# A language model's embedding stage: the last step of eight tiles runs as two steps of four, with a gather semaphore of their own and key copies woven between their sums

## The chip, the cores and the metric

The kernel runs on one core of a Trainium2 chip. The metric is the device time of one execution in microseconds (us). A core has five engines that run side by side and meet through semaphores: TensorE (PE; its weight loads are listed as PEld), VectorE (DVE), ScalarE (ACT), GpSimd (POOL) and SyncE (SP).

## The reference, cut to what matters

The model has an embedding and two layers. Only the embedding and the first half of the first attention matter here. A sequence is 256 tokens, there are 64 of them. Each token position has three hashed n-grams (of 2, 3 and 4 tokens), and each hash picks a row of 64 numbers out of a table of 125,000 rows. The three rows are added and divided by four; the result is normalised over its 64 numbers twice (once as the residual's norm, once inside attention), scaled by gamma and shifted by beta, and multiplied by the query and key weights. The attention is over sequences: its logits sum over all 256 positions.

```python
for n in (2, 3, 4):
    idx = _ngram_hash(byte_ids, n)
    out = out + jnp.pad(tables[n][idx], ((0, 0), (n - 1, 0), (0, 0)))
h = out / 4
...
mn = (m - mu) * jax.lax.rsqrt(var + EPS) * gamma + beta
q = (mn @ Wq).reshape(N, L, H, C)
k = (mn @ Wk).reshape(N, L, H, C)
```

## The kernel before, in words

The function `embed_and_logits` (L203) does this. The 16,384 token positions lie in 128 tiles of 128 positions; a step takes G = 8 tiles, and there are 16 steps, numbered 0 to 15. Every engine has its own program, written out by hand, and one loop over the steps:

- SP (L238 to L251) loads the tokens, the identity, the query and key weights, and then the weights of all later stages.
- POOL (L253 to L268) issues 24 gathers a step, eight tiles by three tables. A gather fetches 128 rows of 256 bytes into `gath`, which has two buffers; odd steps use buffer 1. Its landing adds 16 to `picked[0]` or `picked[1]`. Ahead of a step POOL waits for the row numbers (`rows_ready`) and for the buffer (`gath_free`).
- VectorE (L316 to L348) waits until all 24 gathers of the step have landed (L320), writes the row numbers of the step after the next (L321), adds the three rows (L322, L324), multiplies by 0.25 (L326), copies into the residual `H` (L328) and forms mean, centred values and the sum of squares (L329 to L337), all over 128 partitions by 512 numbers. It then waits for ScalarE's square root, takes the reciprocal (L340) and writes the scaled rows `ys` (L342). Then come four key copies, one for each pair of heads, from PSUM to `qk` (L346). Behind the loop it copies the finished logits out (L348).
- ScalarE (L354 to L365) takes the square root (L357), applies gamma and beta to the transposed rows, once into `yt` (L360) and once into `YT`, which a later stage reads (L361), and makes the four query copies (L365).
- TensorE (L388 to L403) transposes the rows two tiles at a time (L391), projects each pair of heads to queries and keys (L375, L376) into one of two PSUM buffers, and adds the pair's logits to `ps_att` (L384). A pair's logits wait for its query and key copies, and pair p + 2 is projected only behind the logits of pair p, since both use one PSUM buffer.

The order on TensorE in a step is written out:

```python
project(0, 0)
project(1, 1)
logits(0, i)
project(2, 0)
logits(1, i)
project(3, 1)
logits(2, i)
logits(3, i)
```

`kit.hold` is a wait on a semaphore, with an increment of a count that nothing waits for. At the end of the stage a barrier over all engines stands ahead of the softmax stage.

Of the kernel before, what the change touches and what calls it, by code (L numbers as in the profile page):

```python
# [40 lines left out]
class Kit:  # L41


    def __init__(self, nc, ctx):
        self.nc, self.ctx = nc, ctx
        self.held = ctx.enter_context(nc.semaphore("held"))


        self.indirect = {stage: [ctx.enter_context(nc.semaphore(f"{stage}{b}")) for b in range(n)]
                         for stage, n in (("picked", 2), ("scattered", 4), ("sent", 4))}  # L50
        self.used = []

    def sb(self, ctx, name, shape, dt=F32):
# [51 lines left out]
def bcast(ap, n):  # L105

    return ap.unsqueeze(2).to_broadcast([ap.shape[0], ap.shape[1], n])
# [93 lines left out]


def embed_and_logits(nc, kit, a, wts, H, YT, LOGITS):  # L203
    G = 8
    STEPS = TILES // G
    with ExitStack() as c:
        sb = lambda n, s, d=F32: kit.sb(c, n, s, d)
# [26 lines left out]
        yt_ready, proj, q_out, k_out, att_done = sem("yt_ready"), sem("proj"), sem("q_out"), sem("k_out"), sem("att_done")  # L234
# [18 lines left out]
        @block.gpsimd  # L253
        def _(pool):
            pool.wait_ge(cleared, 2)
            with pool.Fori(0, STEPS // 2) as i:
                for b in range(2):
                    step = i * 2 + b

                    kit.hold(pool, rows_ready, step + 1)  # L260
                    kit.hold(pool, gath_free, step + 1)
                    for t in range(G):
                        for n in range(3):

                            pool.indirect_dma_start(  # L265
                                gath[:, b, n, t, :], None, a[f"emb{n + 2}"],
                                bass.IndirectOffsetOnAxis(ap=rows_now[:, b, n, t:t + 1], axis=0),
                                bounds_check=VOCAB - 1, oob_is_err=False).then_inc(picked[b], 16)  # L268

        @block.vector  # L270
        def _(dve):
# [44 lines left out]
            with dve.Fori(0, STEPS // 2) as i:  # L316
                for b in range(2):
                    step = i * 2 + b

                    kit.hold(dve, picked[b], 16 * 3 * G * i + 16 * 3 * G)  # L320
                    dve.tensor_copy(rows_now[:, b], hs[:, :, bass.ds(step * G + 2 * G, G)]).then_inc(rows_ready, 1)  # L321
                    dve.tensor_tensor(sq[:], gath[:, b, 0], gath[:, b, 1], ALU.add)  # L322
                    dve.drain()
                    dve.tensor_tensor(cen[:], sq[:], gath[:, b, 2], ALU.add).then_inc(gath_free, 1)  # L324
                    dve.drain()
                    dve.tensor_scalar(h_now[:], cen[:], 0.25, None, ALU.mult)  # L326
                    dve.drain()
                    dve.tensor_copy(H[:, bass.ds(step * G, G), :], h_now[:])  # L328
                    dve.tensor_reduce(st[:, 0], h_now[:], AX_X, ALU.add)  # L329
                    dve.drain()  # L330
                    dve.tensor_scalar(st[:, 1], st[:, 0], 1.0 / D, None, ALU.mult)
                    dve.drain()
                    dve.tensor_tensor(cen[:], h_now[:], bcast(st[:, 1], D), ALU.subtract)
                    dve.drain()
                    dve.tensor_tensor(sq[:], cen[:], cen[:], ALU.mult)
                    dve.drain()
                    dve.tensor_reduce(st[:, 2], sq[:], AX_X, ALU.add).then_inc(ssum, 1)  # L337

                    dve.wait_ge(root, step + 1)
                    dve.reciprocal(st[:, 3], st[:, 1])  # L340
                    dve.drain()
                    dve.tensor_tensor(ys[:], cen[:], bcast(st[:, 3], D), ALU.mult).then_inc(ys_ready, 1)  # L342
                    for p in range(4):

                        kit.hold(dve, proj, step * 4 + p + 1)
                        dve.tensor_copy(qk[:, p % 2, 1, :], ps_qk[:, p % 2, 1, :]).then_inc(k_out, 1)  # L346
            dve.wait_ge(att_done, 1)
            dve.tensor_copy(LOGITS[:], ps_att[:])  # L348

        @block.scalar  # L350
        def _(act):
            act.wait_ge(w_in, 48)
            act.wait_ge(cleared, 4)
            with act.Fori(0, STEPS) as i:  # L354

                kit.hold(act, ssum, i + 1)
                act.activation(st[:, 1], st[:, 2], ACT.Sqrt, bias=eps2[:], scale=(1 + LN_EPS) / D).then_inc(root, 1)  # L357

                kit.hold(act, t_done, i + 1)
                act.activation(yt[:], ps_t[:], ACT.Identity, bias=gb[:, 1:2], scale=gb[:, 0:1]).then_inc(yt_ready, 1)  # L360
                act.activation(YT[:, bass.ds(i * 4, 4), :], ps_t[:], ACT.Identity, bias=gb[:, 1:2], scale=gb[:, 0:1]).then_inc(yt_ready, 1)  # L361
                for p in range(4):

                    kit.hold(act, proj, i * 4 + p + 1)
                    act.activation(qk[:, p % 2, 0, :], ps_qk[:, p % 2, 0, :], ACT.Copy).then_inc(q_out, 1)  # L365

        @block.tensor
        def _(pe):
            pe.wait_ge(w_in, 48)
            pe.wait_ge(cleared, 4)  # L370

            pe.matmul(ps_att[:].rearrange("p a t -> p (a t)"), zer[:, 0:P], zer[:], start=True, stop=False, skip_group_check=True)

            def project(p, b):
                pe.matmul(ps_qk[:, b, 0, :], wqk[:, p, :], yt[:].rearrange("p a t -> p (a t)"), start=True, stop=True)  # L375
                pe.matmul(ps_qk[:, b, 1, :], wqk[:, 4 + p, :], yt[:].rearrange("p a t -> p (a t)"), start=True, stop=True).then_inc(proj, 1)  # L376

            def logits(p, i):
                kit.hold(pe, q_out, i * 4 + p + 1)
                kit.hold(pe, k_out, i * 4 + p + 1)  # L380
                for h in range(2):
                    r = slice(64 * h, 64 * h + 64)
                    for s in range(8):
# [4 lines left out]
            with pe.Fori(0, STEPS) as i:  # L388
                kit.hold(pe, ys_ready, i + 1)
                for t in range(4):  # L390
                    tr = pe.transpose(ps_t[:, t, :], ys[:, 2 * t:2 * t + 2, :].rearrange("p a d -> p (a d)"), ident[:])  # L391
                tr.then_inc(t_done, 1)
                kit.hold(pe, yt_ready, 2 * i + 2)
                project(0, 0)
                project(1, 1)
                logits(0, i)
                project(2, 0)
                logits(1, i)
                project(3, 1)
                logits(2, i)  # L400
                logits(3, i)
# [2063 lines left out]
```

## Time and profile before

| what | value |
|---|---|
| median of 3 runs | 3407.31 us (3406.72 to 3408.25) |
| time of the profiled execution | 3409.74 us |
| its span on the core | 3407.8 us |
| busy: PE, PEld, DVE, ACT, POOL | 2310.4, 1454.7, 1941.6, 1188.9, 1440.0 us |
| mean granted TensorE clock | 0.778 |
| gathers of this stage, L265 on POOL | 384, from 12.3 to 523.0 us |
| copy of the finished logits, L348 on DVE | 555.3 us |

The profile is one execution. Times count from the start of the span. An engine's row gives the start, the duration, the line of the kernel, what is written and read, the shape, how many instructions the row stands for, and in brackets how long the engine was idle before it and what ended that. "issue" is idle time in which the engine waited for nothing that the profile shows. The granted clock is a share of TensorE's full 2.4 GHz; it is 1.00 or 0.50, and a value between the two is a mean over a stretch in which it changed. Each projection shows as two matmuls of L375 and two of L376.

### The profile page before, as it was taken

The page shows a single profiled execution, that of the slowest core. Times are in us where ns is not written, and L with a number is a line of the kernel's source. Part 1 is how long each engine was busy: PE and PEld are TensorE (multiplying, and loading weights), DVE is VectorE, ACT ScalarE, POOL GpSimd, SP SyncE. Part 2 cuts the span into 40 slices and gives each one's busy share as a digit, 9 for nine tenths or more (in the row PEclk, how much of TensorE's full clock was granted, in tenths as well). Part 3 has the DMA queues.
Part 4 walks back from the last instruction along what each step waited for, and adds up shares of the span by engine and source line. Part 5 has one row for each costly group of instructions (what it writes and reads, how often), then busy time and mean ns, then how long its engine had stood idle before and what let it go on. Part 6 is the DMA issues. An engine that isn't in the chain of part 4 may idle for free. (4 is left out here: it accounts for less than half of the span.)

```text
span 3407.8 us, 62727 instructions
## 1 busy us (share of the span) xinstructions
PE 2310.4 (68%) x17852; PEld 1454.7 (43%) x17852; DVE 1941.6 (57%) x4598; ACT 1188.9 (35%) x2351; POOL 1440.0 (42%) x1574
## 2 busy tenths in 40 slices
PE   2655647996888887999999954554424431698990
PEld 1333324775666663333333322221223320588880
DVE  2232222336888875777777648898868884111114
ACT  0111112334656653333434346666621110222220
POOL 6777771003333323333333300000007777477771
PEclk9767767997999998999999977676655555655555
DMA  2111110111000004444444512122110000444435
GB/s 57 25 25 24 25 24 8 22 22 31 22 0 0 0 1 83 83 84 84 83 85 87 155 63 111 75 88 97 62 49 25 26 25 26 112 128 126 129 103 148
DMA packets 226574, 206.53 MB, mean 61 GB/s; under 512 B 127899, under 2 KB 171193, under 8 KB 221311
## 3 DMA queue, kind: packets, MB, share of 16 engines
q1 hardware_dynamic: 151423, 146.95, 17.1%
q0 software_dynamic: 30720, 29.62, 3.3%
q10 hardware_dynamic: 44288, 28.32, 2.8%
q8 instruction: 56, 0.92, 0.1%
q14 instruction: 87, 0.71, 0.1%
HBM read 159.68 MB, written 47.25 MB: 61 GB/s over the span
## 5 line engine op out<-in xcount | busy, mean ns | idle before, releaser
L265 POOL DMA_INDIRECT gath<-in_emb,rows_now x384 | 395.0, 1029 | 128.6 <-issue 128.6
L2251 POOL DMA_INDIRECT ys_dram<-y,to x320 | 314.6, 983 | 127.7 <-issue 86.7
L1208 ACT ACTIVATE gate<-ps_g 128x512 f32<-128x512 f32 (+2 forms) x352 | 209.8, 596 | 353.7 <-PE ps_u L1270 279.8
L1921 POOL DMA_INDIRECT xs_dram<-rows,slot_now x256 | 266.0, 1039 | 113.7 <-issue 113.7
L1269 PE MATMUL ps_g<-flt,dense_up 64*128 64x512 f32 x512 | 268.8, 625 | 27.4 <-DVE hid L1144 27.4
L1270 PE MATMUL ps_u<-xw,dense_up 64*128 64x512 f32 x512 | 269.8, 628 | 0.0
L1051 POOL TENSOR_TENSOR hid<-up,wide_r 126x512 f32<-126x512 f32 (+1 forms) x96 | 125.0, 1303 | 251.6 <-DVE up L1144 250.1
L1144 DVE TENSOR_TENSOR hid<-ps_u,gate 128x512 f32<-128x512 f32 x256 | 171.5, 686 | 97.6 <-ACT gate L1208 72.0
L2232 DVE CAST to<-x 128x4 uint32<-128x4 f32 x80 | 14.1, 176 | 318.0 <-DMA ys_dram<-y,to 315.0
L1467 POOL TENSOR_TENSOR rs<-var,half 128x16 f32<-128x16 f32 x8 | 25.0, 3130 | 362.1 <-DVE var L1622 362.1
L346 DVE COPY qk<-ps_qk 128x512 f32<-128x512 f32 x64 | 44.3, 692 | 231.1 <-PE ps_qk L376 231.1
L391 PE MATMUL ps_t<-ident,ys 128*128 128x128 f32 x64 | 17.4, 427 | 233.0 <-DVE ys L342 233.0
L1285 PE MATMUL ps_d<-hid,dense_down 128*64 128x512 f32 x512 | 171.9, 617 | 0.0
L2273 PE MATMUL ps_h<-xt,w 65*128 65x128 f32 x640 | 140.8, 392 | 15.1 <-DMA w<-in_moe_w 12.2
L2282 PEld LDWEIGHTS ps_y<-w,h 128*128 128x128 f32 x640 | 138.8, 299 | 12.3
L2273 PEld LDWEIGHTS ps_h<-xt,w 65*128 65x128 f32 x640 | 128.9, 298 | 27.5 <-issue 25.7
L2103 PE MATMUL ps_x<-ident,rows 128*64 128x128 f32 x128 | 30.2, 416 | 162.4 <-DVE rows L1990 162.4
L715 POOL TENSOR_TENSOR rs<-var,half 128x4 f32<-128x4 f32 x64 | 65.1, 1018 | 177.4 <-DVE var L784 176.4
L2266 PE MATMUL ps_x<-ident,x 128*64 128x128 f32 x320 | 76.0, 386 | 89.8 <-DMA x<-xs_dram 89.6
L1269 PEld LDWEIGHTS ps_g<-flt,dense_up 64*128 64x128 f32 x512 | 80.7, 185 | 117.0 <-issue 114.8
L2282 PE MATMUL ps_y<-w,h 128*128 128x64 f32 x640 | 128.8, 373 | 0.0
L384 PEld LDWEIGHTS ps_att<-qk 64*64 64x64 f32 x2048 | 108.5, 134 | 37.1 <-issue 37.1
(379 smaller groups left out, 6365.4 us busy)
## 6 DMA issues: line engine op xcount, KB each, us to landing
wide_x<-wexp SPq DMA_DIRECT2D x64, 512.0 KB, 7.9
wide_r<-wexp SPq DMA_DIRECT2D x256, 84.0 KB
Bb<-bc_dram SPq DMA_DIRECT2D x16, 1024.0 KB, 4.6
Cb<-bc_dram SPq DMA_DIRECT2D x16, 1024.0 KB, 5.6
w<-in_moe_w ACTq DMA_DIRECT2D x160, 96.0 KB
w<-in_moe_w SPq DMA_DIRECT2D x160, 96.0 KB
xs_dram<-pad SPq DMA_DIRECT2D x8, 1320.0 KB, 16.3
x<-xs_dram SPq DMA_DIRECT2D x80, 132.0 KB
```

The costliest lines, as they stand in the source:

```text
L265: pool.indirect_dma_start(gath[:, b, n, t, :], None, a[f"emb{n + 2}"], bass.IndirectOffsetOnAxis(ap=rows_now[:, b, n, t:t + 1], axis=0), b ...
L384: mm = pe.matmul(ps_att[r, p, :], qk[r, p % 2, 0, 64 * s:64 * s + 64], qk[r, p % 2, 1, 64 * s:64 * s + 64], start=False, stop=False, skip_ ...
L1051: pool.tensor_tensor(hid[r, j], up[r, j], wide_r[r, b, j], ALU.mult).then_inc(s["hid_p"], 1)
L1144: dve.tensor_tensor(up[r, j] if j < MIXED else hid[r, j % SL], ps_u[r, j % 3], gate[r, j % 4], ALU.mult).then_inc(s["upped"], 1)
L1208: act.activation(gate[r, j % 4], ps_g[r, j % 3], ACT.Silu).then_inc(s["gated"], 1)
L1269: pe.matmul(g, w13[one, e, :], flt[one, b], start=True, stop=True)
L1270: mm = pe.matmul(u, w13[other, e, :], xw[other, k], start=True, stop=True)
L1285: mm = pe.matmul(ps_d[q], w, hid[r, j % SL], start=(k == 0), stop=(j >= LAST - 1), **skip)
L1921: pool.indirect_dma_start(xs, bass.IndirectOffsetOnAxis(ap=slot_now[:, q, j, t:t + 1], axis=0), rows[:, q, j, t, :], None).then_inc(s["sca ...
L2251: pool.indirect_dma_start(ys.rearrange("p t d -> (p t) d"), bass.IndirectOffsetOnAxis(ap=to[:, b, t:t + 1], axis=0), y[:, b, t, :], None, ...
L2273: mm = pe.matmul(ps_h[:, b % 2, P * t:P * t + P], w[0:D + 1, b, t, 0:HID], xt[:, b % 2, P * t:P * t + P], start=True, stop=True)
L2282: mm = pe.matmul(ps_y[:, b % 2, D * t:D * t + D], h[:, b % 2, P * t:P * t + P], w[:, b, t, HID:HID + D], start=False, stop=True, **skip)
```

## The change: what it does

Steps 0 to 14 stay steps of eight tiles, and step 15 becomes two steps of four: its first four tiles (`first`) and its last four (`second`, with step number 16 in the semaphore counts). Loops run to step 13 on POOL and VectorE and to step 14 on ScalarE and TensorE; what remains is written out behind them. The gathers are the same in number and order, but those of the last four tiles count on a third semaphore, `picked[2]`. On VectorE the steps 14 and 15 no longer write row numbers ahead, and the order of step 14, `first` and `second` is woven: the first half's sums stand behind step 14's first key copy, and the second half's sums behind the first half's first key copy. All half-wide operations work on half of the columns of the same buffers.

```diff
-                         for stage, n in (("picked", 2), ("scattered", 4), ("sent", 4))}
+                         for stage, n in (("picked", 3), ("scattered", 4), ("sent", 4))}
...
+            def gather(step, b, late=()):
...
+                            pool.indirect_dma_start(
+                                gath[:, b, n, t, :], None, a[f"emb{n + 2}"],
+                                bass.IndirectOffsetOnAxis(ap=rows_now[:, b, n, t:t + 1], axis=0),
+                                bounds_check=VOCAB - 1, oob_is_err=False).then_inc(picked[2 if t in late else b], 16)
+
+            with pool.Fori(0, STEPS // 2 - 1) as i:
                 for b in range(2):
...
+                    gather(i * 2 + b, b)
+            gather(STEPS - 2, 0)
+            gather(STEPS - 1, 1, late=range(HALF, G))
...
+            def sums_of(step, at, b, part=slice(0, G), ahead=True):
+                here = bass.ds(at, part.stop - part.start)
+                if ahead:
+                    dve.tensor_copy(rows_now[:, b], hs[:, :, bass.ds(step * G + 2 * G, G)]).then_inc(rows_ready, 1)
+                dve.tensor_tensor(sq[:, part], gath[:, b, 0, part], gath[:, b, 1, part], ALU.add)
...
+                dve.tensor_reduce(st[:, 2, part], sq[:, part], AX_X, ALU.add).then_inc(ssum, 1)
+
+            def scaled(step, part=slice(0, G)):
+
+                dve.wait_ge(root, step + 1)
+                dve.reciprocal(st[:, 3, part], st[:, 1, part])
+                dve.drain()
+                dve.tensor_tensor(ys[:, part], cen[:, part], bcast(st[:, 3, part], D), ALU.mult).then_inc(ys_ready, 1)
+
+            def keys(step, pairs=range(4), cols=4 * P):
+                for p in pairs:
+
+                    kit.hold(dve, proj, step * 4 + p + 1)
+                    dve.tensor_copy(qk[:, p % 2, 1, 0:cols], ps_qk[:, p % 2, 1, 0:cols]).then_inc(k_out, 1)
...
+            first, second = slice(0, HALF), slice(HALF, G)
+            dve.wait_ge(picked[0], 16 * 3 * G * (STEPS // 2))
+            sums_of(STEPS - 2, (STEPS - 2) * G, 0, ahead=False)
+            scaled(STEPS - 2)
+            keys(STEPS - 2, (0,))
+            dve.wait_ge(picked[1], 16 * 3 * G * (STEPS // 2) - 16 * 3 * (G - HALF))
+            sums_of(STEPS - 1, (STEPS - 1) * G, 1, first, ahead=False)
+            keys(STEPS - 2, (1, 2, 3))
+            scaled(STEPS - 1, first)
+            keys(STEPS - 1, (0,), 2 * P)
+            dve.wait_ge(picked[2], 16 * 3 * (G - HALF))
+            sums_of(STEPS, (STEPS - 1) * G + HALF, 1, second, ahead=False)
+            keys(STEPS - 1, (1, 2, 3), 2 * P)
+            scaled(STEPS, second)
+            keys(STEPS, range(4), 2 * P)
...
+            with act.Fori(0, STEPS - 1) as i:
+                step(i, i * 4)
+            step(STEPS - 1, (STEPS - 1) * 4, slice(0, HALF))
+            step(STEPS, (STEPS - 1) * 4 + HALF // 2, slice(HALF, G))
...
+            with pe.Fori(0, STEPS - 1) as i:
+                step(i)
+            step(STEPS - 1, slice(0, HALF))
+            step(STEPS, slice(HALF, G))
```

The `step` of ScalarE holds the lines of the loop body before (square root, two activations, four query copies) over its part; that of TensorE holds the transposes, projections and logits in the order shown above, over half of the columns for a half.

## Rows read from the trace of the kernel before

**Rows 1.** The page: its head, and L265's group (line, count, busy us, mean ns, idle).

```profile
span 3407.8 us, 62727 instructions
...
L265 POOL DMA_INDIRECT gath<-in_emb,rows_now x384 | 395.0, 1029 | 128.6 <-issue 128.6
```

**Rows 2.** The view of the tile gath: who waited for it (us, times).

```profile
  DVE rows_now L321: 126.8, 16
```

**Rows 3.** The timeline of step 15's gathers, to VectorE's first instruction behind them.

```profile
501.88 1.32 POOL L265 DMA_INDIRECT gath<-in_emb,rows_now  x1 [0.30 <-issue]
...
507.40 1.00 POOL L265 DMA_INDIRECT gath<-in_emb,rows_now  x1 [0.30 <-issue]
...
523.01 1.00 POOL L265 DMA_INDIRECT gath<-in_emb,rows_now  x1 [0.30 <-issue]
525.64 0.18 DVE L321 CAST rows_now<-hs 128x24 uint32 x1 [6.47 <-DMA gath<-in_emb,rows_now]
```

**Rows 4.** The timeline of step 15 from the scaled rows to the copy of the logits.

```profile
533.45 0.69 DVE L342 TENSOR_TENSOR ys<-cen,st 128x512 f32<-128x512 f32 x1
...
534.29 1.08 PE L391 MATMUL ps_t<-ident,ys 128*128 128x128 f32 x4 [12.62 <-DVE ys L342]
535.50 0.78 ACT L360 ACTIVATE yt_now<-ps_t,gb 128x512 f32<-128x512 f32 x1 [2.35 <-PE ps_t L391]
...
537.09 2.05 PE L375 MATMUL ps_qk<-yt_now,wqk 128*128 128x512 f32 x2 [1.71 <-ACT YT L361]
...
551.23 3.40 PE L384 MATMUL ps_att<-qk 64*64 64x64 f32 x64
...
555.30 0.43 DVE L348 COPY LOGITS<-ps_att 128x256 f32<-128x256 f32 x1 [3.16 <-PE ps_att L402]
```

**Rows 5.** The timeline of step 14: key copies of pairs 0 and 1, TensorE behind them.

```profile
509.17 0.69 DVE L346 COPY qk<-ps_qk 128x512 f32<-128x512 f32 x1 [6.85 <-PE ps_qk L376]
...
511.00 0.69 DVE L346 COPY qk<-ps_qk 128x512 f32<-128x512 f32 x1 [1.13 <-PE ps_qk L376]
...
512.61 1.13 PE L375 MATMUL ps_qk<-yt_now,wqk 128*128 128x512 f32 x2
...
514.52 1.90 PE L384 MATMUL ps_att<-qk 64*64 64x64 f32 x32
...
516.35 1.13 PE L375 MATMUL ps_qk<-yt_now,wqk 128*128 128x512 f32 x2
...
518.26 3.40 PE L384 MATMUL ps_att<-qk 64*64 64x64 f32 x64
```

**Rows 6.** The timeline of step 15's sums on VectorE.

```profile
527.28 0.43 DVE L326 TENSOR_SCALAR h_now<-cen 128x512 f32<-128x512 f32 x1
...
530.76 0.69 DVE L337 TENSOR_REDUCE st<-sq 128x8 f32<-128x512 f32 x1
```

**Rows 7.** The groups by line and form: operations of later stages that are 256 wide.

```profile
L795 ACT ACTIVATE ht<-ps_a,ln 128x256 f32<-128x256 f32 x17 | 7.9, 466 | 2.1 <-PE ps_a L909 1.9 <-issue 0.2
...
L426 DVE TENSOR_TENSOR prob<-LOGITS,st 128x256 f32<-128x256 f32 x1 | 0.4, 424 | 0.1
```

**Rows 8.** The groups by line: table loads of the square root and of the sigmoid.

```profile
L357 ACT ACT_TABLE_LOAD x16 | 20.5, 1283 | 236.9 <-DVE st L337 236.9
...
L534 ACT ACT_TABLE_LOAD x1 | 1.3, 1283 | 0.6 <-PE ps_p L573 0.6
```

**Rows 9.** Short stretches: length, busy us of PE, PEld, DVE, ACT, POOL; granted clock, DMA share, GB/s.

```profile
522.00:523.00 1.00, 0.00 (x0) 0.00 (x0) 0.00 (x0) 0.00 (x0) 0.71 (x1) 0.88 0.13 33
523.00:524.00 1.00, 0.00 (x0) 0.00 (x0) 0.00 (x0) 0.00 (x0) 0.99 (x1) 0.50 0.14 33
...
543.00:544.00 1.00, 1.00 (x6) 0.25 (x5) 0.03 (x1) 0.06 (x1) 0.00 (x0) 0.88 0.00 0
```

**Rows 10.** The timeline of an earlier step: first projection and last logits.

```profile
441.11 2.05 PE L375 MATMUL ps_qk<-yt_now,wqk 128*128 128x512 f32 x2 [1.71 <-ACT YT L361]
...
453.75 3.40 PE L384 MATMUL ps_att<-qk 64*64 64x64 f32 x64
```

More of the change, by code:

```diff
@@ L255, in _ @@
             pool.wait_ge(cleared, 2)
-            with pool.Fori(0, STEPS // 2) as i:
-                for b in range(2):
[L258 to L268, printed above, removed]
+            def gather(step, b, late=()):
+                kit.hold(pool, rows_ready, step + 1)
+                kit.hold(pool, gath_free, step + 1)
+                for t in range(G):
+                    for n in range(3):
+                        pool.indirect_dma_start(
[3 more added lines that the diff above has]
+            with pool.Fori(0, STEPS // 2 - 1) as i:
+                for b in range(2):
+                    gather(i * 2 + b, b)
+            gather(STEPS - 2, 0)
+            gather(STEPS - 1, 1, late=range(HALF, G))
         @block.vector
@@ L315, in _ @@
                 dve.tensor_copy(rows_now[:, b], hs[:, :, b * G:(b + 1) * G]).then_inc(rows_ready, 1)
-            with dve.Fori(0, STEPS // 2) as i:
+            def sums_of(step, at, b, part=slice(0, G), ahead=True):
[4 more added lines that the diff above has]
+                dve.drain()
+                dve.tensor_tensor(cen[:, part], sq[:, part], gath[:, b, 2, part], ALU.add).then_inc(gath_free, 1)
+                dve.drain()
+                dve.tensor_scalar(h_now[:, part], cen[:, part], 0.25, None, ALU.mult)
+                dve.drain()
+                dve.tensor_copy(H[:, here, :], h_now[:, part])
+                dve.tensor_reduce(st[:, 0, part], h_now[:, part], AX_X, ALU.add)
+                dve.drain()
+                dve.tensor_scalar(st[:, 1, part], st[:, 0, part], 1.0 / D, None, ALU.mult)
+                dve.drain()
+                dve.tensor_tensor(cen[:, part], h_now[:, part], bcast(st[:, 1, part], D), ALU.subtract)
+                dve.drain()
+                dve.tensor_tensor(sq[:, part], cen[:, part], cen[:, part], ALU.mult)
+                dve.drain()
+                dve.tensor_reduce(st[:, 2, part], sq[:, part], AX_X, ALU.add).then_inc(ssum, 1)
@@ L317, in _ @@
+            with dve.Fori(0, STEPS // 2 - 1) as i:
                 for b in range(2):
-                    step = i * 2 + b
                     kit.hold(dve, picked[b], 16 * 3 * G * i + 16 * 3 * G)
[L321 to L346, printed above, removed]
+                    sums_of(i * 2 + b, (i * 2 + b) * G, b)
@@ new lines, in _ @@
+                    scaled(i * 2 + b)
+                    keys(i * 2 + b)
+            first, second = slice(0, HALF), slice(HALF, G)
[6 more added lines that the diff above has]
+            keys(STEPS - 2, (1, 2, 3))
@@ L353, in _, with step @@
             act.wait_ge(cleared, 4)
[L354 to L361, printed above, removed]
-                for p in range(4):
-                    kit.hold(act, proj, i * 4 + p + 1)
-                    act.activation(qk[:, p % 2, 0, :], ps_qk[:, p % 2, 0, :], ACT.Copy).then_inc(q_out, 1)
+            def step(n, at, part=slice(0, G)):
+                tiles = (part.stop - part.start) // 2
+                kit.hold(act, ssum, n + 1)
+                act.activation(st[:, 1, part], st[:, 2, part], ACT.Sqrt, bias=eps2[:], scale=(1 + LN_EPS) / D).then_inc(root, 1)
+                kit.hold(act, t_done, n + 1)
+                act.activation(yt[:, 0:tiles], ps_t[:, 0:tiles], ACT.Identity, bias=gb[:, 1:2], scale=gb[:, 0:1]).then_inc(yt_ready, 1)
+                act.activation(YT[:, bass.ds(at, tiles), :], ps_t[:, 0:tiles], ACT.Identity, bias=gb[:, 1:2], scale=gb[:, 0:1]).then_inc(yt_ready, 1)
+                for p in range(4):
+                    kit.hold(act, proj, n * 4 + p + 1)
+                    act.activation(qk[:, p % 2, 0, 0:tiles * P], ps_qk[:, p % 2, 0, 0:tiles * P], ACT.Copy).then_inc(q_out, 1)
+            with act.Fori(0, STEPS - 1) as i:
+                step(i, i * 4)
+            step(STEPS - 1, (STEPS - 1) * 4, slice(0, HALF))
+            step(STEPS, (STEPS - 1) * 4 + HALF // 2, slice(HALF, G))
         @block.tensor
@@ L372, in _, with project, logits @@
             pe.matmul(ps_att[:].rearrange("p a t -> p (a t)"), zer[:, 0:P], zer[:], start=True, stop=False, skip_group_check=True)
[L374 to L380, printed above, removed]
+            def project(p, b, tiles):
+                rows = yt[:, 0:tiles].rearrange("p a t -> p (a t)")
+                pe.matmul(ps_qk[:, b, 0, 0:tiles * P], wqk[:, p, :], rows, start=True, stop=True)
+                pe.matmul(ps_qk[:, b, 1, 0:tiles * P], wqk[:, 4 + p, :], rows, start=True, stop=True).then_inc(proj, 1)
+            def logits(p, n, tiles):
+                kit.hold(pe, q_out, n * 4 + p + 1)
+                kit.hold(pe, k_out, n * 4 + p + 1)
                 for h in range(2):
                     r = slice(64 * h, 64 * h + 64)
-                    for s in range(8):
+                    for s in range(2 * tiles):
                         mm = pe.matmul(ps_att[r, p, :], qk[r, p % 2, 0, 64 * s:64 * s + 64], qk[r, p % 2, 1, 64 * s:64 * s + 64],
@@ L386, in logits, with step @@
                 return mm
[L388 to L391, printed above, removed]
-                tr.then_inc(t_done, 1)
[L393 to L401, printed above, removed]
+            def step(n, part=slice(0, G)):
+                tiles = (part.stop - part.start) // 2
+                kit.hold(pe, ys_ready, n + 1)
+                for t in range(tiles):
+                    at = part.start + 2 * t
+                    tr = pe.transpose(ps_t[:, t, :], ys[:, at:at + 2, :].rearrange("p a d -> p (a d)"), ident[:])
+                tr.then_inc(t_done, 1)
+                kit.hold(pe, yt_ready, 2 * n + 2)
+                project(0, 0, tiles)
+                project(1, 1, tiles)
+                logits(0, n, tiles)
+                project(2, 0, tiles)
+                logits(1, n, tiles)
+                project(3, 1, tiles)
+                logits(2, n, tiles)
+                logits(3, n, tiles)
+            with pe.Fori(0, STEPS - 1) as i:
+                step(i)
+            step(STEPS - 1, slice(0, HALF))
+            step(STEPS, slice(HALF, G))
             pe.matmul(ps_att[:].rearrange("p a t -> p (a t)"), zer[:, 0:P], zer[:], start=False, stop=True,
```

3 lines of the change are left out of this document (2 added, 1 removed).

## The prediction

> **What bounds the kernel now.** I read the page first, for the span and the costliest lines, then the tile view of the gather buffer, then the timeline of the last two of the sixteen steps, and the granted clock last. The page has POOL's gathers as one of the largest groups: 384 of them, 395.0 us busy, with 128.6 us of issue time between them [rows 1]. That is 1.03 + 0.33 us a gather, 24 gathers and some 33 us a step, and VectorE waited for what they fetch 16 times, 126.8 us in all [rows 2]. So fifteen of sixteen steps hide their arithmetic behind POOL's next gathers; it is POOL's pace that sets the stage. Only behind the last gather does nothing hide: it starts at 523.01, VectorE takes the rows at 525.64 [rows 3], and the logits are copied out at 555.30 [rows 4]. This tail of about 30 us is what the change works on. What comes after it (softmax, row attention) waits for that copy and for nothing started earlier, so a microsecond off the tail is one off the span.
>
> **The bookkeeping.** The profiled execution has a span of 3407.8 us [rows 1] and took 3409.74; the median of the unprofiled runs is 3407.31. I work out how far the copy at 555.30 moves and take that from the median. About 0.2% of the time, 6.8 us, is what a measurement of this kernel can tell from no change.
>
> **The first half, up to its projections.** The twelfth gather of the last step starts at 507.40; by the last gather's distance from issue to use (523.01 to 525.64, 2.63) its rows are there at 510.03 [rows 3]. VectorE has then just copied the first keys of step 14 (509.17 + 0.69 [rows 5]), so it starts at 510.05. The sums of eight tiles take 5.81 from the index copy at 525.64 [rows 3] to the end of the last reduction at 531.45 [rows 6]. The index copy (0.10 to the next start) is dropped; six operations over 512 elements shrink from 0.69 to the 0.42 of a 256-wide one [rows 6, 7], 0.27 each; two short ones over 512 (0.43 [rows 6]) have no 256-wide row of their kind here, between no saving and half of it I take 0.13 each. That makes 3.83, so 513.9.
>
> Queued behind this on VectorE are the key copies of pairs 1 to 3 of step 14. Pair 1's was at 511.00 [rows 5] and now ends at 514.6; TensorE, which wanted it at 514.52, starts about 0.15 later than the copy's end, as it does behind the scaled rows (533.45 + 0.69 to 534.29 [rows 4]). That is a slip of some 0.3, and step 14's last logits end at 522.0 instead of 518.26 + 3.40 [rows 5]. ScalarE's square root waits behind its own query copies of step 14, not for the sums; VectorE's scaling is ready by 521 and is hidden behind those logits, even with a table load of 1.28 [rows 8].
>
> From the transposes to the first projection took 2.80 (534.29 to 537.09 [rows 4]). Two transposes instead of four save 0.54 of 1.08; the two activations shrink from 0.78 [rows 4] to the 0.47 of a 256-wide one [rows 7], 0.3 each on this path. So 1.7, and the projections start at 523.8.
>
> **The second half, with TensorE at its upper clock level.** A projection pair and a pair's logits take 1.91 and 1.83 at that level (512.61, 514.52, 516.35 [rows 5]), 0.96 and 0.92 for half the columns. A whole step is 4 x 1.91 + 2 x 1.83 + 3.40 = 14.7, a half one 7.35. After two projections, one logits and a third projection TensorE is out of work at 527.6: the next logits need pair 1's keys, and those now stand behind VectorE's second sums. These start when the last gather lands. POOL's gathers run 1.00 alone and up to 1.32 beside VectorE work [rows 3]; the mean of 1.029 [rows 1] over 24 makes 0.7 to 0.8 us a step. The first half's sums now lie beside the last twelve gathers, where nothing did: between no delay and 0.8 I take 0.8, because the work there is of the same kind. So they start at 526.4, end at 530.25, pair 1's keys at 530.7, and TensorE resumes at 530.85 after 3.2 us idle. The rest of the first half (three logits and a projection, 3.7) ends at 534.55. Pair 3's copies end at 533.3; square root, reciprocal and scaling take 531.45 to 534.14 before [rows 4, 6], 2.69 with the load, and 1.14 without it and half as wide: 534.45. Transposes at 534.6, projections at 536.3, last logits at 543.65. The copy out followed the last logits by 0.67 (551.23 + 3.40 to 555.30 [rows 4]): 544.3. The gain would be 11.0.
>
> On the table load: the trace has one before each of the 16 square roots, all inside a loop, but one alone for the sigmoid line that is entered by straight code [rows 8]. The changed steps are straight code behind a loop, so I take none; with one in the second half, 1.2 of the gain goes. The Trainium skill, ScalarE: Activation LUTs, section "Table sets: the hidden batching unit", says that cheap functions such as copy and identity are in every set. By that rule no second load is needed, and the sum keeps its 1.2.
>
> **The clock.** The sum above has TensorE at 2.4 GHz throughout, and the rows speak against it. After step 14's logits the clock went to 0.50 within 522 to 523, 1.3 us after the last matmul, and came back only at 543 [rows 9], 6 us after the projections began at 537.09 [rows 4]. So the last step took 17.5 (537.09 to 554.63) where 14.7 is the full-clock time; the step at 441.11 took 16.0 (to 453.75 + 3.40 [rows 10]). A start at 1.2 GHz cost 2.8 and 1.3 there; in the middle 2.1. The new order has a wait of 3.2 us in the middle of a half step, and a second stretch, between the halves, with only two transposes in 1.7 us. I take a start at the lower level behind each: 4.2. That leaves 11.0 - 4.2 = **6.8 us**, and 3407.3 - 6.8 = **3400.5**.
>
> The Trainium skill, TensorE: Matmul & The Clock Gate, section "Part 1: The HAM clock gate", says that the throttled state is the default and that activity releases it; by that rule a kernel that splits its matmuls into shorter bursts pays again for each. The trace agrees for the idle time between steps, 0.50 until 543; no row of it shows a wait of 3 us inside a step.
>
> **Costed at nothing.** SP: its weight loads are long done, nothing of it is moved. POOL's 24 gathers keep their order; only the semaphore of half of them is another. The two index copies left out fed no gather. Code run once behind the loops: the first pass of each loop, just as new to its engine, paced its gathers as the others do; the price if that is not so is the slower rival.
>
> **Rivals.**
> - One clock start instead of two: the clock falls in the wait for the keys and rises soon enough to stay up over the transposes. 11.0 - 2.1 = 8.9, 3398.4. For it: 3.7 us of logits and projections run without a gap ahead of the transposes. Chance 0.27.
> - The clock never falls: 11.0, 3396.3. Against it the fall after 1.3 us. Chance 0.08.
> - The clock stays down until the second half's projections: no row shows logits at 1.2 GHz nor whether they bring it back, since every rise came under projections. The remaining 3.7 doubles and a start of 2.1 follows: 5.8, a gain of 5.2, 3402.1. Chance 0.18.
> - Nothing gained: the first half's rows are not used early, because their wait comes out with the last gather (the counts, or gathers that finish out of turn): the same tail in two pieces, 3407. Chance 0.05.
> - Slower: POOL's straight code. If each of its last 48 gathers took 0.32 more, as the longest does [rows 3], everything slides 15.4: 6.8 - 15.4 = -8.6, 3415.9. From 0.14 a gather on the gain is gone. Against it the even pace of first passes. Chance 0.04.
>
> **How the numbers follow.** The forecast, two starts, has 0.38. Its own bounds are two cheap ones (2.6) and two dear ones (5.7), gains of 8.4 and 5.3, 3398.9 to 3402.0; the load takes up to 1.2 from any case. Faster by over 0.2% are the cases of one and no start (0.35) and just under half of the forecast's own: 0.52. Within 0.2% are the rest of it, the long low stretch and nothing gained: 0.44. Slower 0.04. The range runs from the gain of 11.0 to the long low stretch with a dear start and the table load (5.2 - 0.7 - 1.2 = 3.3): 3396.3 to 3404.0. It leaves out nothing gained, slower, and a little past each end.
>
> **What would show it.** In the changed profile: two sets of half-wide sums, at 510 and at about 526.4; pair 1's key copy of step 14 at about 513.9; an idle TensorE of about 3 us before pair 1's logits of the first half; no table load after the last loop; the copy out at 548.5; the clock at 0.50 in that wait and again in the second half's projections. The forecast is wrong if the clock is 1.00 throughout or stays at 0.50 to the end, if the last gather lands later than 526.4, or if gathers after the loop are spaced wider than 1.30.

## The result, and the profile after

The change made the kernel faster: 3393.44 us in the median of 8 runs (3391.36 to 3399.47), beside 3408.07 us for the kernel before (8 runs on the same chip). The ratio is 0.996 [0.9951, 0.9969], 14.6 us less. The forecast was 6.8 us less, 3400.5, within 3396.3 to 3404.0; the result lies 2.9 us below that range.

The page of the kernel after, its head and the group of the gathers:

```profile
span 3389.5 us, 62767 instructions
...
L264 POOL DMA_INDIRECT gath<-in_emb,rows_now x384 | 395.0, 1029 | 128.6 <-issue 128.6
```

POOL's pace is what it was [rows 1]. The timeline of the kernel after, from the first half's sums to the copy of the logits (rows between those shown are left out):

```profile
509.67 0.42 DVE L326 TENSOR_TENSOR sq<-gath 128x256 f32<-128x256 f32 x1 [0.39 <-DMA gath<-in_emb,rows_now]
...
513.13 0.42 DVE L341 TENSOR_REDUCE st<-sq 128x4 f32<-128x256 f32 x1
513.47 0.68 DVE L354 COPY qk<-ps_qk 128x512 f32<-128x512 f32 x1
514.64 1.90 PE L421 MATMUL ps_att<-qk 64*64 64x64 f32 x32
...
521.71 0.44 PE L430 MATMUL ps_t<-ident,ys 128*128 128x128 f32 x2
523.02 1.00 POOL L264 DMA_INDIRECT gath<-in_emb,rows_now  x1 [0.30 <-issue]
523.44 1.05 PE L412 MATMUL ps_qk<-yt_now,wqk 128*128 128x256 f32 x2 [1.29 <-ACT YT L392]
525.50 0.42 DVE L354 COPY qk<-ps_qk 128x256 f32<-128x256 f32 x1 [5.43 <-PE ps_qk L413]
525.84 0.41 DVE L326 TENSOR_TENSOR sq<-gath 128x256 f32<-128x256 f32 x1
526.98 0.96 PE L421 MATMUL ps_att<-qk 64*64 64x64 f32 x16
529.16 0.42 DVE L341 TENSOR_REDUCE st<-sq 128x4 f32<-128x256 f32 x1
530.05 0.93 PE L421 MATMUL ps_att<-qk 64*64 64x64 f32 x16 [1.05 <-DVE qk L354]
533.72 0.44 PE L430 MATMUL ps_t<-ident,ys 128*128 128x128 f32 x2
535.45 0.67 PE L412 MATMUL ps_qk<-yt_now,wqk 128*128 128x256 f32 x2 [1.29 <-ACT YT L392]
541.25 1.80 PE L421 MATMUL ps_att<-qk 64*64 64x64 f32 x32
543.72 0.42 DVE L378 COPY LOGITS<-ps_att 128x256 f32<-128x256 f32 x1 [1.83 <-PE ps_att L446]
```

The first half's sums end at 513.55, its projections start at 523.44 beside the last gathers, and the second half's sums start when the last gather has landed and the key copy at 525.50 is done. The logits are copied out at 543.72, 11.6 us before 555.30 [rows 4], from a last gather that starts at the same 523.02. The clock, from the short stretches of the kernel after (columns as in [rows 9], PEclk is the third number from the end):

```profile
522.00:523.00 1.00, 0.15 (x2) 0.00 (x0) 0.00 (x0) 0.73 (x2) 0.71 (x1) 1.00 0.13 33
523.00:524.00 1.00, 0.56 (x2) 0.50 (x3) 0.00 (x0) 0.29 (x1) 0.98 (x1) 0.80 0.17 33
524.00:526.00 2.00, 2.00 (x7) 1.56 (x6) 0.51 (x2) 0.39 (x1) 0.01 (x1) 0.50 0.07 16
526.00:527.00 1.00, 1.00 (x4) 0.35 (x2) 0.83 (x3) 0.00 (x0) 0.00 (x0) 0.50 0.00 0
527.00:528.00 1.00, 1.00 (x18) 0.93 (x18) 0.85 (x4) 0.39 (x1) 0.00 (x0) 1.00 0.00 0
528.00:536.00 8.00, 5.66 (x61) 4.44 (x62) 3.05 (x9) 1.97 (x5) 0.00 (x0) 1.00 0.00 0
```

It falls once, soon after the first transposes, is back to 1.00 from 527 on, and stays there to the end of the stage. So the projections of the first half's pairs 0 and 1 ran almost wholly at the lower level (523.44 to 526.98, 3.5 us), and that cost nearly nothing: TensorE then waited for pair 1's keys anyway, which stand behind the second sums, and this wait shrank to 1.05 us.

Two things stay to explain. The copy moved by 11.6 us, the span by 18.3 (3407.8 to 3389.5) and the median by 14.6: something behind the copy became faster too. And the forecast's clock starts were not paid in this execution, which was the fastest of the 8 (3391.36), so that its course need not be that of the median.

### The profile page after: what moved, and what is told of

Same layout as the page of the kernel before. It is cut to its first block and busy times, and to the rows that moved or that the text cites. A ratio compares the mean times of both kernels' runs of the same rounds, so it can differ in the third digit from the quotient of the medians.

```text
span 3389.5 us, 62767 instructions
## 1 busy us (share of the span) xinstructions
PE 2331.3 (69%) x17868; PEld 1481.1 (44%) x17868; DVE 1936.6 (57%) x4611; ACT 1189.9 (35%) x2357; POOL 1439.9 (42%) x1574
## 5 line engine op out<-in xcount | busy, mean ns | idle before, releaser
L2278 DVE COPY y<-ps_y 128x256 f32<-128x256 f32 x80 | 34.0, 425 | 330.1 <-PE ps_y L2326 325.4
L354 DVE COPY qk<-ps_qk 128x512 f32<-128x512 f32 (+1 forms) x68 | 44.8, 660 | 226.6 <-PE ps_qk L413 226.6
L2317 PE MATMUL ps_h<-xt,w 65*128 65x128 f32 x640 | 151.3, 414 | 11.5 <-DMA w<-in_moe_w 8.4
L2326 PEld LDWEIGHTS ps_y<-w,h 128*128 128x128 f32 x640 | 149.9, 321 | 13.5
L2317 PEld LDWEIGHTS ps_h<-xt,w 65*128 65x128 f32 x640 | 138.0, 317 | 24.6 <-issue 22.4
L2326 PE MATMUL ps_y<-w,h 128*128 128x64 f32 x640 | 139.0, 395 | 0.0
## 6 DMA issues: line engine op xcount, KB each, us to landing
xs_dram<-pad SPq DMA_DIRECT2D x8, 1320.0 KB, 16.3
```

Source lines behind the costliest of these rows:

```text
L2317: mm = pe.matmul(ps_h[:, b % 2, P * t:P * t + P], w[0:D + 1, b, t, 0:HID], xt[:, b % 2, P * t:P * t + P], start=True, stop=True)
L2326: mm = pe.matmul(ps_y[:, b % 2, D * t:D * t + D], h[:, b % 2, P * t:P * t + P], w[:, b, t, HID:HID + D], start=False, stop=True, **skip)
```

## Experiments on the stage itself

**One step, written out.** The last step stays one of eight tiles, but runs behind the loops as straight code.

```diff
+            gather(STEPS - 1, 1)
...
+            sums_of(STEPS - 1, (STEPS - 1) * G, 1, ahead=False)
+            scaled(STEPS - 1)
+            keys(STEPS - 1)
```

> Step 15 stays one step of eight tiles, but runs as straight code behind the loops; no half steps, no own semaphore, no weaving. If the gain of 11.6 us in this stage comes from the halves: the logits are copied out at about 554.0 instead of 555.3, earlier by the one table load of 1.28 us that the straight code does not need, and nothing else. If straight code behind the loops is itself what pays: well below 550. For the rest of the gain (some 3 us of the medians behind the stage): if it comes from the code lying differently, it is here too, total about 3403 to 3404; if it comes from when the later stages begin, total about 3406 to 3407.

Measured: 0.9966 [0.9954, 0.9978], 12.8 us less, with the copy out at 552.73, only 2.6 us earlier. ScalarE's groups of this run have one table load fewer than the 16 of [rows 8]:

```profile
L382 ACT ACT_TABLE_LOAD x15 | 19.2, 1283 | 224.9 <-DVE st L341 224.9
```

That is 1.3 of the 2.6 us. The rest is the clock, which came up within 539 to 540, 3.6 us after the first projection; in the kernel before it was 6 us [rows 9], and the step took 17.5 us from the first projection to the end of the last logits instead of 16.3. The other 10 us of this run lie behind the copy (12.0 in the profile), and the whole is more than either reading of the expectation allowed.

**Two halves, not woven.** Each half's sums stand behind all key copies of what comes before it (arguments shortened).

```diff
+            keys(STEPS - 2)
+            dve.wait_ge(picked[1], ...)
+            sums_of(STEPS - 1, ..., first, ahead=False)
+            scaled(STEPS - 1, first)
+            keys(STEPS - 1, range(4), 2 * P)
+            dve.wait_ge(picked[2], ...)
+            sums_of(STEPS, ..., second, ahead=False)
```

> Halves and own semaphore are kept; the sums of a half stand behind all key copies of the step before, not between them. If the weaving pays: first sums begin at about 519.3 (behind pair 3's keys of step 14) instead of 509.7, second sums at about 532 instead of 525.8, logits copied out at 546.5 with the clock up throughout, up to 551 with two starts at the lower level; 3 to 7 us later than the changed kernel. If the half steps alone pay and the order does not matter: within 1 us of 543.7.

Measured: 0.9984 [0.9975, 0.9993], 5.7 us less, the copy out at 554.58, 0.7 us earlier than before and later than the 546.5 to 551 that were expected. The timeline of this run, and below it the clock of its second half:

```profile
519.46 0.41 DVE L326 TENSOR_TENSOR sq<-gath 128x256 f32<-128x256 f32 x1
...
534.19 0.41 DVE L326 TENSOR_TENSOR sq<-gath 128x256 f32<-128x256 f32 x1
...
544.58 1.60 PE L419 MATMUL ps_att<-qk 64*64 64x64 f32 x16
...
554.58 0.42 DVE L376 COPY LOGITS<-ps_att 128x256 f32<-128x256 f32 x1 [2.29 <-PE ps_att L444]
```

```profile
540.00:553.00 13.00, 12.11 (x68) 9.06 (x68) 1.70 (x4) 2.29 (x6) 0.00 (x0) 0.50 0.01 2
```

The first sums start 9.8 us later than in the kernel after, the second 8.4. The VectorE code behind the stage lies where it does in the kernel after (table below), so 5.7 us instead of 14.6 and 11.9 (two batches) leave 6 to 9 us to the weaving: **the weaving is what gains**, and the halves alone gain little or nothing. The second half ran at the lower level throughout: a pair's logits took 1.60 us where they take 0.96 at the upper one. So not all of the 10.9 us between the two copies is the order alone. From the last gather (524.28) to the copy are 30.3 us here, 20.7 in the kernel after, and 26.9 in an execution of it below whose second half stayed at the lower level as well (550.6 from 523.74).

**The first gap filled.** Three matmuls with zeros behind the first half's transposes (arguments shortened).

```diff
                 tr.then_inc(t_done, 1)
+                for _ in range(fill):
+                    pe.matmul(ps_att, zer[:, 0:P], zer[:], start=False, stop=False)
```

> The changed kernel, with three matmuls of zeros added to the logits behind the first half's transposes, to fill TensorE's 1.3 us without work before its projections. In the changed kernel the clock is at the lower level from 523.4 to 527.1. If that costs what I put down for a start at the lower level (2.1 us): the logits are copied out at 541.6 instead of 543.7. If the time is hidden, because the next logits wait for keys behind the second sums anyway: the clock stays at 1.00, the first half's four projections take 1.9 instead of 3.5 us, TensorE's wait before pair 1's logits grows from 1.05 to about 2.6, and the copy stays within 0.3 of 543.7.

Measured: 3396.39 us, 0.9963 [0.9949, 0.9976], while the kernel after had 3397.52, 0.9967 [0.9956, 0.9978], on that chip: no difference that these show. In the profile the copy came at 547.14, later than the kernel after's 543.72 and its 544.70 here, and than either value expected. The timeline of the filled kernel:

```profile
523.87 0.67 PE L412 MATMUL ps_qk<-yt_now,wqk 128*128 128x256 f32 x2
...
530.27 1.52 PE L421 MATMUL ps_att<-qk 64*64 64x64 f32 x16 [2.49 <-DVE qk L354]
...
537.20 1.19 PE L412 MATMUL ps_qk<-yt_now,wqk 128*128 128x256 f32 x2 [1.29 <-ACT YT L392]
```

The clock held over the first projections (0.67 a pair of matmuls instead of 1.05). TensorE then was early, waited 2.49 us for the keys, and the clock fell there (0.67 within 530 to 531) and once more at 537. That is the two starts of the forecast, price 2.9 us (23.6 us from the last gather at 523.58 to the copy, where the kernel after took 20.7). In these executions the fall in the first gap is the cheap one; the medians do not show it.

## Experiments on what lies behind the copy

**The copy made later.** Eight memsets of a gather buffer with drains, between the wait for the logits and their copy, on the kernel after and on the one before.

```diff
             dve.wait_ge(att_done, 1)
+            for n in range(8):
+                dve.memset(gath[:, n % 2], 0.0)
+                dve.drain()
```

> The changed kernel with some 11.4 us of idle-making memsets on VectorE between the last logits and their copy, so that the later stages begin about when they do in the kernel before. If the 3 us (medians; 6.7 in the profiled execution) behind the stage come from when the later stages begin: total about 3408, and the causal attention's passes take the 7.46 us of before each. If they come from the code lying differently: total about 3393.4 + 11.4 = 3405, and the passes stay at 7.42.

> The kernel before with the same memsets, so that the later stages begin some 11.4 us later. If the later stages' time does not hang on their beginning: 3408.1 + 11.4 = 3419.5 within 1. If it does: off that by 2 to 4 us either way, with the difference in causal attention, the scan stage or the expert stages.

Measured: the memsets moved the copy by 14.1 to 14.4 us. On the kernel after this gave 3407.24 (0.9992 [0.9982, 1.0001]), 3.8 us less than before where the change alone gave 14.6 and 11.9: 8 to 11 us lost for some 14 added. In the profiled execution, at 3414.31, the second slowest of 11, the clock fell late and stayed at 0.50 through the second half: without the memsets its copy would have come at 564.70 - 14.1 = 550.6. On the kernel before it gave 1.0011 [1.0002, 1.002]: 4.2 us more for 14.4. So a microsecond at the copy is not always one at the end, and it was not the start time that did it, as the next runs show.

**Hardly any work in the same place.** The same eight, one or 32 memsets, each of one number a partition; as a control, 16 memsets on POOL.

```diff
+            for n in range(8):
+                dve.memset(gath[:, n % 2, 0, 0, 0:1], 0.0)
+                dve.drain()
```

> The kernel before with the eight memsets of e4_before_wait, but over one column each instead of 1536, so that the later stages begin some 1 us later and not 14.4. The instructions are the same in number and place. If what e4 lost of its 14.4 us behind the stage (10.6 in the profile, 10.2 in the medians) comes from the code lying differently: it is lost here too, total some 9 below the kernel before, L747 at 228 ns. If it comes from when the later stages begin: total 0 to 2 above the kernel before, L747 at 267 ns.

> As e6_before_tiny with one memset and its drain instead of eight: VectorE's later code moves by 2 instructions instead of 16. If any move of that code takes the later stages out of the state of before: L747 at 228 ns, causal attention 501 to 504, total 5 to 8 below the kernel before. If it takes a move of more than 2: L747 at 267, 506, total within 2.

> As e6_before_tiny with 32 memsets and drains: a move by 64 instructions, and 5 us more on the path. If every move helps: L747 at 228 ns, total no more than 1 above the kernel before. If the place counts, not the move, a third value can come: causal attention anywhere from 501 to 507.

> The kernel before with 16 one-column memsets on POOL behind its last gather, off the path: POOL's later code moves, VectorE's does not. If only VectorE's code counts: L747 at 267 ns, causal attention 506, total within 2 of the kernel before. If POOL's counts as well: causal attention off 506 by 2 or more.

Measured: eight 0.998 [0.9971, 0.9989], 6.3 us **less**, though the copy comes 1.3 us later; one 0.9983 [0.9973, 0.9992], 6.0 less; 32 put the copy 4.5 us later and gave 1.0009 [1.0, 1.0019]; POOL's 1.0001 [0.9991, 1.001]. The eight on the kernel after:

> The changed kernel with the eight small memsets of e6_before_tiny, 1.3 us on the path. If the changed kernel has already left the slow state of before: L747 stays at 228 ns, causal attention 501 to 504, total 0 to 3 above the changed kernel (some 9 to 14 below the kernel before). If the move adds its own gain whatever it starts from: total 5 below the changed kernel.

Measured: 3392.91, 0.9956 [0.9939, 0.9972], 15.9 us less than before, no slower than without them. Two instructions that do nothing useful, on VectorE alone, gain 6 us in the kernel before.

**The place of the code.** The last runs moved VectorE's later code by chosen amounts. The fillers stand where VectorE waits for the first gathers. The built VectorE program of the kernel after is 81 instructions longer than that of the kernel before, so 175 more make 256.

```diff
                 dve.tensor_copy(rows_now[:, b], hs[:, :, b * G:(b + 1) * G]).then_inc(rows_ready, 1)
+            for n in range(128):
+                dve.memset(sq[:, 0, 0:1], 0.0)
+                dve.drain()
```

> The kernel before with 256 instructions more on VectorE (128 tiny memsets of sq with their drains), put ahead of the embedding's loop, where VectorE waits some 30 us for the first gathers, so that they cost nothing themselves. All of VectorE's later code lies 256 instructions further on. The trace's instruction queue moved 0.92 MB in 56 packets, 16.4 KB each. The Trainium skill, Runtime: NRT & Kernel Launch, section Instruction fetch mechanics, says that an engine's code is fetched in blocks of 16 KiB, 256 instructions. Theory, place within a block: the same place in the next block gives the time of the kernel before, ratio 1.000 (within 0.0015), the mean of nm in causal attention at 267 ns as in its two profiles, causal attention 506 us, and 2850 to 2856 us behind the copy of the logits. Rival, any other place is better than this one: as with 2 instructions, ratio 0.998, nm 228 ns, 2845 us behind the copy. Rival, the memsets at the tail gave the 6 us by their own work and not by the place: no gain in this run nor in the next.

> The kernel before with 258 instructions more (129 tiny memsets with their drains) in the same place ahead of the loop: two more than in the run beside it. Theory, place within a block: as with 2 instructions alone, ratio 0.998 (some 6 us less than before), nm 228 ns, causal attention 503.6, 2845 to 2847 us behind the copy. Rival, any other place is better: the same here and in the run beside it. Rival, the work at the tail and not the place: ratio 1.000, nm 267 ns.

> The kernel after with 175 instructions more on VectorE in the same place ahead of the loop (87 tiny memsets with drains, one more drain). Its own VectorE code is 81 longer than that of the kernel before, so its later stages lie 256 further on than in the kernel before. Theory, place within a block: nm back at 267 ns, 2850 to 2856 us behind the copy, and the ratio to before shows what the change is worth in its own stage alone: 5 to 11 us, 0.9968 to 0.9985, where the whole gain was 12 to 15. Rival, the change speeds the later stages by itself (an earlier start, other phases of the clock): 0.996 and 2845 us behind the copy as before, nm 228 ns.

> The kernel after with 229 instructions more in the same place: its later VectorE code lies 310 further on than in the kernel before, which in a block of 256 is the 54 of the run that only wrote out the last step, whose 2840.5 us behind the copy were the fewest of all. Theory, place within a block: 2840 to 2842 us behind the copy, some 4 us less than the kernel after, ratio to before 0.9945 to 0.996. Rival, the differences between moved kernels are those between executions: as the kernel after, 0.996 to 0.9967, 2845 us behind the copy.

Measured, each beside the kernel before at 3409.66: 256 more 1.0001 [0.9992, 1.001]; 258 more 0.9989 [0.998, 0.9998], 3.7 us less, in sign as expected but under the 6; the kernel after with 175 more 3402.06, 0.9981 [0.9972, 0.999], **7.6 us less**; with 229 more 3388.98, 0.9944 [0.9931, 0.9958], 20.7 us less and the fastest of all. In the table, "again" is a second profile of an unchanged kernel, "behind the copy" is the span less the start of the copy of the logits, "nm" the mean of one VectorE instruction of causal attention (L747 of the kernel before), 64 of them, and "first to last" the time from the start of the first of the 64 to that of the last.

| VectorE's later code moved by | the same modulo 256 | nm, ns | first to last, us | behind the copy, us |
|---|---|---|---|---|
| 0 (before; again; 16 more on POOL) | 0 | 267, 268, 266 | 470.0, 469.9, 470.1 | 2852.5, 2855.6, 2850.3 |
| 256 (before; after with 175 more) | 0 | 264, 265 | 469.7, 470.1 | 2852.1, 2853.5 |
| 2, 258 | 2 | 228, 229 | 467.5, 467.4 | 2845.9, 2845.2 |
| 16 (eight tiny; eight large memsets) | 16 | 228, 228 | 465.8, 465.5 | 2845.1, 2842.0 |
| 54 (one step), 310 (after with 229 more) | 54 | 228, 228 | 465.0, 465.1 | 2840.5, 2842.4 |
| 64 (32 tiny) | 64 | 228 | 467.7 | 2849.7 |
| 81 (after; again; not woven; filled) | 81 | 228 each | 467.3, 466.9, 467.1, 466.9 | 2845.8, 2845.4, 2848.8, 2844.6 |
| 97 (after with eight large; eight tiny memsets) | 97 | 226, 227 | 467.1, 467.6 | 2847.8, 2845.4 |

The five executions with the later code where it stood before, or 256 further, spent 2850.3 to 2855.6 us behind the copy; every other 2840.5 to 2849.7, whatever else was edited. "First to last" tells the places apart more sharply: 469.7 to 470.1 us at 0 and 256, 465.0 to 467.7 elsewhere, and executions at one place lie within some 0.5 of each other. In the kernel after with 175 more the code of TensorE, ScalarE and POOL stays where the change puts it, and the long times are back: it is VectorE's place that counts. Moves by 128 were not tried, so it is not shown that the period is 256 and not 128. Other stages also move between executions of one kernel: the state scan took 547.9 us before and 546.4 again, 544.7 after and 542.4 again, where the second profiles were expected within 0.5 of the first, and the second batch of the kernel after came 11.9 us below before where 14 to 17 were expected. At 310 the change gives 6 to 9 us more than at its own 81; in the profiles 3.4 of that lie behind the copy (2845.8 to 2842.4). One place where it shows, four passes of nm in causal attention, in the timeline of the kernel before:

```profile
1006.88 0.17 DVE L747 TENSOR_SCALAR nm<-mx 128x8 f32<-128x8 f32 x1
1014.19 0.37 DVE L747 TENSOR_SCALAR nm<-mx 128x8 f32<-128x8 f32 x1
1022.05 0.42 DVE L747 TENSOR_SCALAR nm<-mx 128x8 f32<-128x8 f32 x1
1029.53 0.17 DVE L747 TENSOR_SCALAR nm<-mx 128x8 f32<-128x8 f32 x1
```

of the kernel before with 256 more:

```profile
1007.23 0.17 DVE L750 TENSOR_SCALAR nm<-mx 128x8 f32<-128x8 f32 x1
1014.55 0.35 DVE L750 TENSOR_SCALAR nm<-mx 128x8 f32<-128x8 f32 x1
1022.40 0.42 DVE L750 TENSOR_SCALAR nm<-mx 128x8 f32<-128x8 f32 x1
1029.88 0.17 DVE L750 TENSOR_SCALAR nm<-mx 128x8 f32<-128x8 f32 x1
```

and with 258 more:

```profile
1006.52 0.17 DVE L750 TENSOR_SCALAR nm<-mx 128x8 f32<-128x8 f32 x1
1013.84 0.17 DVE L750 TENSOR_SCALAR nm<-mx 128x8 f32<-128x8 f32 x1
1021.51 0.43 DVE L750 TENSOR_SCALAR nm<-mx 128x8 f32<-128x8 f32 x1
1028.99 0.17 DVE L750 TENSOR_SCALAR nm<-mx 128x8 f32<-128x8 f32 x1
```

At the place of before, two of every four are long, elsewhere one, and the pass between 1014.19 and 1022.05 is 7.86 us where the pass up to 1021.51 is 7.67. Over the 64 passes nm alone makes 17.1 - 14.6 = 2.5 us; the state scan and the routing differ by some microseconds as well, with no single row that carries it. The rows of the queue that brings VectorE's instructions, from the page of the kernel before and from that of the kernel before with 256 more:

```profile
q14 instruction: 87, 0.71, 0.1%
q14 instruction: 89, 0.73, 0.1%
```

That is 8.2 KB a packet, and two packets more for 256 instructions; the other such queue, q8, has 56 packets of 16.4 KB in both. The Trainium skill, Runtime: NRT & Kernel Launch, section "Instruction fetch mechanics", says that code comes in blocks of 16 KiB, 256 instructions, and that a taken branch out of the window that is held makes the engine wait for a fetch. Two packets for 256 instructions and the return at 256 agree with the first. The long nm is not such a wait. The DMA view of the kernel before from 1000 to 1035 us, in which two of the long passes lie:

```profile
DMA packets 0, 0.00 MB, mean 0 GB/s; under 512 B 0, under 2 KB 0, under 8 KB 0
```

No packet of any kind moved there, so nothing was fetched from memory. That the place of the code decides is shown; by what means it makes an instruction longer stays open.

**Where the change's own share lies.** The kernel after with 175 more has the later stages as before, so its 7.6 us [3.4 to 9.5] are the change's own share. Its clock in the profiled execution, copy out at 548.86:

```profile
526.00:532.00 6.00, 3.32 (x36) 2.44 (x36) 4.30 (x12) 1.15 (x3) 0.00 (x0) 1.00 0.03 5
532.00:534.00 2.00, 2.00 (x18) 1.26 (x13) 0.09 (x1) 0.11 (x1) 0.00 (x0) 0.76 0.00 0
534.00:542.00 8.00, 6.71 (x43) 5.03 (x42) 1.37 (x4) 1.86 (x5) 0.00 (x0) 0.50 0.00 0
```

Here the clock outlived the first gap and fell behind the wait for the keys (2.68 us), so the second half's projections paid. Its last gather also started 1.7 us later than in the kernel after, at 524.68; why is not shown, as the unchanged kernel before had it at 523.01 and, again, at 524.02. From that gather to the copy are 24.2 us, in the kernel after 20.7, before 32.3.

## Why the prediction missed

- **The step that failed** is "so a microsecond off the tail is one off the span", and with it the range: its upper gain was that of a tail without any clock start, 11.0, and nothing in it allowed the stages behind to change: "Costed at nothing" weighs POOL's straight code, and not where VectorE's later code comes to lie. Moved VectorE code gave them 14.6 - 7.6 = 7.0 us (11.9 - 7.6 = 4.3 by the kernel after's second batch, on another chip); the last column of the table has as much, 2845.8 and 2845.4 beside 2850.3 to 2855.6. The two copies of a step, its woven order and the code for halves made it, by length and not by purpose.
- **The clock term (4.2 us) came near on average and was wrong in form.** The change's own 7.6 us [3.4 to 9.5] stand beside the forecast's 6.8, but by other courses, so that nearness is luck. No profiled execution of the change without the filler showed the two starts that I priced. Four showed a fall in the first gap, hidden behind the wait for the keys (copy out at 543.72 and 544.70, at 544.80 with 229 more, and at 544.89 with the eight tiny memsets ahead of it; almost the case I called "the clock never falls", chance 0.08, though it fell). Two showed a fall behind that wait that costs the second half (548.86, and 550.6 worked out above). The two profiles of the kernel after itself are the fastest executions of their batches (3391.36 of up to 3399.47, 3391.90 of up to 3402.62), so how often each course comes is not known. The runs of the kernel after spread over 8 us, those before over 2.6. The Trainium skill, TensorE: Matmul & The Clock Gate, section "Part 1: The HAM clock gate", says that how many matmuls run slow differs from run to run of one kernel; these profiles agree.
- **The all-upper sum came out, though its condition did not:** 11.0 forecast with the copy at 544.3, 11.6 at 543.72, with a clock that fell where it was hidden. In part errors cancelled: POOL's delay below was not paid, and the second half was longer. First sums 3.83 forecast, 3.88 measured; second 3.83 and 3.74. Transposes to projection 1.7, measured 1.73 in both halves. Second half from projection to the end of its logits 7.35, measured 7.60. First projections 523.8, measured 523.44. No table load behind the loop, as forecast.
- **Two terms were too dear.** The wait for pair 1's keys was 1.05 us in the profile of the kernel after, not 3.2, because the slower projections had used it up; where the clock held it was 2.49 to 2.78. POOL's delay by the first half's sums was 0, not 0.8: from the first of step 15's gathers to the last were 30.75 us, 30.81 before. Two gathers beside the sums took 1.11 and 1.03 instead of 1.00, but the one that took 1.32 beside the scaling of step 14's rows [rows 3] was not stretched.
- **The slower rival did not come:** POOL's straight-line gathers are the same 1.029 us as in the loop.

## What to carry to other kernels

When a difference is a few microseconds, run a control that only moves code, two dummy instructions on the busy engine and then 256, the move at which the slow place came back here, before the change is credited or blamed for stages it does not touch. Arithmetic behind the last transfer can be halved at the cost of one more semaphore, but it gains only if the early half is woven ahead of work that would otherwise hold it. Where TensorE must idle, look for a place ahead of a wait for another engine: in the profiled executions here a clock start there was nearly free, and filling that gap moved the fall to where it cost 2.9 us, though the medians did not tell the two kernels apart.

## What the hardware did that was not expected

- Two instructions more on VectorE made later stages 6.0 us faster, and 256 more changed nothing (1.0001); 16 more on POOL changed nothing either. The VectorE instruction that was longer at one place than at another (267 ns and 228 in the mean) was so in a stretch without a single DMA packet.
- In the unwoven kernel TensorE worked from 540.89 on with hardly a gap (12.11 of 13 us) and the clock stayed at 0.50 to 553; in the kernel after it was back by 527, 3.6 us after the first projection.
- With the same instructions in the stage, the clock fell within 523 to 524 in the kernel after and within 532 to 534 in that with 175 more: 24.2 us instead of 20.7 from the last gather to the copy.
